# Group norm statistics from every second position row, and new step orders in a software-pipelined conv, attention and expert kernel

## The chip, the cores and the metric

The kernel runs on one core of one Trainium2 chip. The time is device microseconds (us) of one execution; the median of three runs is compared. Five engines work side by side: TensorE (PE in the profile, with its weight loads as PEld), VectorE (DVE), ScalarE (ACT), GpSimd (POOL) and SyncE (SP), which here only issues transfers. Each has one queue of instructions in a fixed order, and they meet at semaphores.

## The reference

The input is 32 images of 56 x 56 positions with 64 channels, float32.

```python
def reference(x, ...):
    x = x + relu(conv3x3(group_norm(x, 32 groups), soft_sign(kernel)))
    t = x as (32, 3136, 64)
    t = t + attention(layer_norm(t))      # 8 heads, softmax over positions for K, over 8 features for Q
    t = t + experts(layer_norm(t))        # 8 experts, the best 2 of each token, exact gelu
    return t as images
```

The change touches the group norm. It takes, for each image and each pair of neighbouring channels, mean and variance over all 56 x 56 positions:

```python
g = v.reshape(B, H, W, 32, 2)
m, s = mean(g, axis=(1, 2, 4)), var(g, axis=(1, 2, 4))
return (g - m) / sqrt(s + 1e-5)
```

## The kernel before

The 32 images are worked in 16 pairs; a pair fills the 128 partitions in most stages. The program runs in 18 turns. In each turn every engine goes once through a list of steps, and a step works on the pair of this turn or on that of one or two turns earlier (its "behind"). So three pairs are in work at a time: one is loaded, normalised and convolved; the one before goes through layer norm, attention, gating and the sorting of its tokens by their pair of experts; the one before that is written to DRAM, sorted. From turn 5 on, each turn also takes 12 blocks of 512 sorted tokens through their two experts (the steps whose names begin with `b_`). So turns 0 to 4 are early turns without blocks, turns 5 to 15 are full ones, and in the last two the pairs run out. A tail of blocks with two halves of their own follows.

**How a step finds its place.** `STEPS` and `BLOCK_STEPS` (L97 to L245) hold, for every step and every engine that has a part in it, a list of numbers, one for each instance. `program` sorts an engine's instances by these numbers modulo `SPAN` = 160.56, and the quotient adds to "behind". The numbers are only keys: an engine does its instances in that order, each as soon as its semaphores let it. PSUM banks of the stages ahead of the experts are dealt out in the order of TensorE's steps, four in turn, so a fill waits until the fill four places earlier has been read.

**Steps that the prediction names** (a pair's image is i, a part b):

- `clear` (SP) copies an empty block in DRAM over one that will be filled; in turn 1 each also clears two or three blocks of the expert classes. `raw_free` waits for transposes and then loads half of the next image (L641, L642); `tok` loads the pair's tokens; `b_ld` loads a block and its weights, after the block three places earlier has been stored.
- `tx` turns four rows of positions at a time: TensorE transposes `raw` (L994), ScalarE writes the result into `xpad` (L863). `raw` holds every image twice: partitions 64 to 127 as it is, partitions 0 to 63 shifted by one row of positions, so that a 3 x 3 kernel takes two of its rows in one product.
- `stats` (VectorE) takes BN_STATS of seven pieces of eight rows for each image (L1452), clears the border of `xpad` (L1456, L1457, L1459) and aggregates (L1460). `gs` multiplies the four statistics with the matrices `pair_mean` and `pair_diff` on TensorE (L998, L999), of which only rows 64 to 127 are filled; VectorE copies the result (L1464). `gs_end` makes scale and shift in 15 small dependent steps (L1479 to L1483, with the Newton steps L1254 to L1259). `norm` (ScalarE, L838) applies them in place, and `cv` convolves (L1007, 24 products a part).
- `yt` turns the convolution back (L1017) and VectorE adds it to the tokens `x_tok` (L1491). The `ln_` steps are the two layer norms. `k` and `qv` are the projections: for `qv` ScalarE takes V out (L845) and VectorE Q into `QT` (L1510), which frees the bank. `exp`, `kt`, `cx`, `m`, `qn`, `qb` and `out` are the attention: `cx` ends in `ctx_m` on VectorE (L1550), `m` is the product with it (L1055), `qn` divides Q on GpSimd (L771), `qb` transposes QT (L1036). `kmax` (L1526) comes once a turn.
- `gate_a` to `route_d` and `queue_a`, `queue_b` (VectorE) choose the experts and give every token its place. `sorted` (GpSimd) waits for `route_d`; the 49 steps `sc` scatter the tokens' rows to DRAM (L789).
- A block: `b_xt` transposes it in, `b_h0` and `b_h1` are its hidden layers (L1097, gelu L914), `b_y0` and `b_y1` the outputs (L1106), `b_ev` the bias, `b_yt` the way back (L1123) and VectorE's sum with weights (L1582 to L1588); `b_sc` scatters the result in four pieces (L795).

**Constants.** GpSimd makes them at the start, one after the other, each waiting for the one before (L729 to L763; the sign matrices at L740 to L746). TensorE's first instruction waits for `POOL_CONSTS` of them.

Of the kernel before, what the change touches and what calls it, by code (L numbers as in the profile page):

```python
# [17 lines left out]
NB = 7  # L18
# [55 lines left out]
for turn_ in range(FIRST_TURN, TURNS):  # L74
# [23 lines left out]
        sp=(0, 0, 17.24, 118.4, 121.84, 122.26, 122.68, 126.97, 127.07, 130.43, 131.23, 131.54, 131.8,))),  # L98
    ("tx", GROUPS_OF_ROWS, 0, dict(
        pe=(1.99, 6.42, 9.46, 9.62, 10.24, 10.34, 14.89, 23.93, 25.28, 25.61, 28.13, 31.41, 32.09, 33.21,),  # L100
        act=(11.16, 11.28, 11.41, 12.17, 12.42, 13.82, 15.49, 27.34, 30.95, 32.05, 32.54, 34.07, 34.22, 35.54,))),
    ("raw_free", ((0, 0), (0, 1), (1, 0), (1, 1)), 0, dict(
        sp=(15.52, 15.8, 15.93, 46.62,))),
    ("stats", tuple((i, k) for i in range(2) for k in range(4)), 0, dict(
        dve=(17.52, 25.99, 29.83, 34.98, 38.52, 42.94, 45.01, 46.91,))),
    ("gs", ((),), 0, dict(
        pe=(48.03,),
        act=(3.75,),
        dve=(49.74,))),
    ("gs_end", ((),), 0, dict(  # L110
        dve=(49.82,))),
    ("norm", tuple((r,) for r in range(4)), 0, dict(
        act=(55.26, 61.23, 78.96, 96.55,))),
    ("cv", CONV_BATCHES, 0, dict(
        pe=(57.29, 62.98, 82.72, 94.73, 103.22, 107.54, 129.95, 137.06,),
        act=(64.53, 68.79, 87.6, 105.73, 108.1, 112.45, 142.5, 150.85,))),
    ("tok", ((),), 0, dict(
        sp=(140.16,))),
    ("yt", BATCHES, 0, dict(
        pe=(151.55, 155.26, 156.93, 167.76, 171.89, 173.73, 178.35,),  # L120
        dve=(164.35, 165.43, 168.95, 169.94, 175.83, 177.45, 180.76,))),
    ("ln_m", tuple((0, b) for b in range(NB)), 1, dict(
        dve=(8.47, 9, 13.66, 14.2, 16.35, 21.81, 22.05,))),
    ("ln_x", tuple((0, b) for b in range(NB)), 1, dict(
        dve=(9.92, 12.05, 14.74, 19.13, 20.74, 22.89, 23.43,))),
    ("ln_sq", tuple((0, b) for b in range(NB)), 1, dict(
        act=(11.55, 14.87, 16.48, 20.33, 22.6, 24.63, 26.72,))),
    ("ln_v", tuple((0, b) for b in range(NB)), 1, dict(
        dve=(13.12, 15.81, 19.66, 21.28, 23.96, 25.36, 29.19,))),
    ("ln_r", ((0,),), 1, dict(  # L130
        dve=(30.35,))),
    ("ln_c", tuple((0, b) for b in range(NB)), 1, dict(
        dve=(33.26, 33.8, 34.34, 35.36, 41.4, 47.6, 48.64,))),
# [53 lines left out]
    ("gate_a", ((),), 1, dict(  # L187
        dve=(129.66,))),
    ("gate_e", ((),), 1, dict(
        act=(143.38,))),  # L190
    ("route_a", ((),), 1, dict(
        dve=(139.32,))),
    ("rt", ((),), 1, dict(
# [1463 lines left out]
```

## Time and profile before

| | |
|---|---|
| median of three runs | 3021.63 us (3019.34 to 3021.65) |
| the profiled execution | 3030.93 us |
| its span, first to last instruction | 3029.2 us |
| mean granted TensorE clock | 0.946 of full speed |
| PE, DVE, ACT, POOL busy | 2621.2, 2241.7, 1870.6, 1798.8 us |

The profiled execution is one execution with the hardware profiler on. Busy time is the time in which an engine had an instruction under way; "idle before" is the engine's gap ahead of an instruction, put down to what ended it. The granted clock is what the throttle let TensorE have, with 1.00 as 2.4 GHz and 0.5 as 1.2 GHz.

### The profile page before, as it was taken

To read this page: it belongs to the slowest core of one execution; us is meant where nothing else is said; L and a number is where in the kernel's file an instruction comes from. 1 tells how busy PE (TensorE), PEld (TensorE's weight loads), DVE (VectorE), ACT (ScalarE), POOL (GpSimd) and SP (SyncE) were. 2 spreads that over 40 slices of the span, in tenths; PEclk is the share of its full clock that TensorE was granted. 3 is DMA by queue.
4 is the path that set the end of the run, shared out by engine and by line. 5 is a ranking of instruction groups with operands and counts; after the bars stand their busy time and mean duration, and the time that the engine had idled before them with its cause. 6 is when DMAs were issued, how large, how long until landed. Compare 5 with 4: busy or idle time off the path is not lost.

```text
span 3029.2 us, 59798 instructions
## 1 busy us (share of the span) xinstructions
PE 2621.2 (87%) x19582; PEld 1461.8 (48%) x19582; DVE 2241.7 (74%) x5086; ACT 1870.6 (62%) x3378; POOL 1798.8 (59%) x1781
## 2 busy tenths in 40 slices
PE   3786786889999999999999999999999977659996
PEld 2454454545454545454555544454545443226664
DVE  3588888887878888787979797878888876324443
ACT  2254353456767677676766676767676755537774
POOL 0014354537575757575757667575757575767776
PEclk7897887989999999999999999999999997979998
DMA  7924142241625343443535252625352422236662
GB/s 152 220 97 113 47 111 79 88 141 54 179 77 167 90 153 105 138 122 124 134 100 157 87 155 58 184 63 166 91 159 76 135 71 64 83 105 183 174 165 72
DMA packets 358050, 358.84 MB, mean 118 GB/s; under 512 B 247403, under 2 KB 273142, under 8 KB 351920
## 3 DMA queue, kind: packets, MB, share of 16 engines
q1 hardware_dynamic: 305776, 276.21, 34.2%
q0 software_dynamic: 51968, 78.81, 7.8%
q8 instruction: 161, 2.64, 0.4%
q14 instruction: 145, 1.19, 0.1%
HBM read 268.47 MB, written 151.99 MB: 139 GB/s over the span
## 4 chain that ended last, share of the span: by engine, by line
DVE 33%; PE 31%; issue 13%; POOL 9%; ACT 9%; SPq 3%; DMA 1%; POOLq 0%; DVEq 0%; ACTq 0%
PE psum L1007 9%; POOL out L795 7%; PE psum L1097 3%; PE psum L1030 3%; ACT xpad L838 3%; PE psum L1076 2%; POOL rows L789 2%; PE psum L1060 2%; PE psum L1106 2%; DVE QT L1348 2%; ACT h_sb L914 1%; DVE lnv L1277 1%; PE psum L1022 1%; DVE y_w L1582 1%; ACT xpad L863 1%
## 5 line engine op out<-in xcount | busy, mean ns | idle before, releaser
L789 POOL DMA_INDIRECT rows<-R,place_at x784 | 797.9, 1018 | 394.6 <-issue 276.1
L795 POOL DMA_INDIRECT out<-o_sb,xb x624 | 648.0, 1039 | 436.0 <-DVE o_sb L1588 235.8
L1007 PE MATMUL psum<-xpad,conv_w 128*64 128x392 f32 x3072 | 535.7, 500 | 23.9 <-ACT xpad L838 23.6
L914 ACT ACTIVATE h_sb<-psum,wb 128x512 f32<-128x512 f32 x624 | 394.5, 684 | 178.9 <-PE psum L1097 163.1
L1007 PEld LDWEIGHTS psum<-xpad,conv_w 128*64 128x64 f32 x3072 | 218.5, 137 | 333.0 <-issue 332.4
L1097 PE MATMUL psum<-xts,wb 64*128 64x512 f32 x1248 | 360.9, 655 | 20.2 <-ACT h_sb L914 19.9
L1106 PE MATMUL psum<-h_sb,wb 128*64 128x512 f32 x1248 | 326.5, 619 | 23.5 <-ACT h_sb L914 18.2
L771 POOL TENSOR_TENSOR QT<-QT,q_sum 112x512 f32<-112x512 f32 x112 | 120.9, 1094 | 282.1 <-DVE q_sum L1535 281.6
L795 POOL DMA_INDIRECT out<-o_sb,xpad x216 | 219.8, 1018 | 83.8 <-issue 69.8
L1030 PE MATMUL psum<-WT,conv_y 128*112 128x256 f32 x896 | 226.8, 391 | 30.6 <-DVE QT L1510 23.1
L863 ACT COPY xpad<-psum 128x448 f32<-128x448 f32 x224 | 135.9, 650 | 135.7 <-PE psum L994 134.0
L994 PE MATMUL psum<-ident,raw 112*128 112x112 f32 x896 | 134.9, 295 | 96.9 <-DVE x_tok L1491 48.9
L845 ACT COPY vk<-psum 112x256 f32<-112x256 f32 x224 | 80.5, 371 | 215.5 <-PE psum L1030 213.9
L1030 PEld LDWEIGHTS psum<-WT,conv_y 128*112 128x112 f32 x896 | 156.8, 181 | 112.2 <-issue 42.9
L946 ACT ACTIVATE h_sb<-psum,R 128x256 f32<-128x256 f32 x432 | 163.4, 489 | 62.5 <-PE psum L1164 61.5
L994 PEld LDWEIGHTS psum<-ident,raw 112*128 112x128 f32 x896 | 106.4, 159 | 150.1 <-issue 82.3
L838 ACT ACTIVATE xpad<-xpad,gn 128x784 f32<-128x784 f32 (+2 forms) x160 | 159.4, 1028 | 9.8 <-DVE gn L1483 8.8
L1598 DVE TENSOR_SCALAR y_sb<-psum,R 128x256 f32<-128x256 f32 x108 | 47.3, 479 | 155.6 <-PE psum L1164 155.6
L1277 DVE TENSOR_REDUCE lnv<-ln_sq 128x7 f32<-128x448 f32 x224 | 137.5, 614 | 33.1 <-ACT ln_sq L828 29.1
L1097 PEld LDWEIGHTS psum<-xts,wb 64*128 64x128 f32 x1248 | 96.0, 188 | 123.0 <-issue 84.0
L920 ACT ACTIVATE y_sb<-psum,wb 128x512 f32<-128x512 f32 x156 | 106.4, 682 | 75.5 <-PE psum L1106 74.5
L1106 PEld LDWEIGHTS psum<-h_sb,wb 128*64 128x64 f32 x1248 | 71.9, 138 | 153.2 <-issue 101.5
(223 smaller groups left out, 5214.3 us busy)
## 6 DMA issues: line engine op xcount, KB each, us to landing
rows<-rows SPq DMA_DIRECT2D x236, 264.0 KB, 7.6
xb<-rows SPq DMA_DIRECT2D x156, 264.0 KB, 2.8
wb<-w_of SPq DMA_DIRECT2D x156, 258.5 KB, 3.3
R<-w_of SPq DMA_DIRECT2D x108, 258.5 KB, 2.9
x_tok<-in_x SPq DMA_DIRECT2D x16, 1568.0 KB, 6.6
raw<-in_x SPq DMA_DIRECT2D x32, 448.0 KB
xpad<-rows SPq DMA_DIRECT2D x108, 132.0 KB
raw<-in_x SPq DMA_DIRECT2D x32, 440.0 KB
```

The costliest lines, as they stand in the source:

```text
L789: pool.indirect_dma_start(rows[:, :], bass.IndirectOffsetOnAxis(ap=place_at[:, j:j + 1], axis=0), R[:, j, :], None) \
L795: pool.indirect_dma_start(out_rows, bass.IndirectOffsetOnAxis(ap=block_rows[:, t, COL_ID:COL_ID + 1].bitcast(U32), axis=0), tokens[:, t, : ...
L838: ins = act.activation(part, part, ACT.Identity, bias=shift[h, :], scale=scale[h, :])
L863: act.copy(dst, src[:, 0:448].rearrange("p (k r h) -> p r h k", k=4, h=2)) \
L914: act.activation(h_sb[:, e, q, :], psum[:, HB0 + e, :], ACT.Gelu, bias=w2b[:, i, e, 2 * C + q:2 * C + q + 1]).then_inc(S["h_ready"], 1)
L946: act.activation(h_sb[:, e, q, t], psum[:, HB0 + 2 * q + e, t], ACT.Gelu, bias=t_w2[:, k % TAIL_W, v, e, 2 * C + q:2 * C + q + 1]) \
L994: ins = pe.transpose(dst[:, TQ * r:TQ * r + TQ], raw[0:TQ, 4 * grp + r, :], ident[0:TQ, 0:TQ])
L1007: ins = pe.matmul(dst[64 * i:64 * i + 64, 0:CBL], conv_w[:, t, :], xpad[:, i, r0:r0 + CROWS, dx:dx + HW], start=(t == 0), stop=(t == 5))
L1030: ins = pe.matmul(dst[0:LC, 256 * c:256 * c + 256], t[:, o:o + LC], WT4[:, 0:2, :].rearrange("p w m -> p (w m)"), start=True, stop=True)
L1097: ins = pe.matmul(psum[:, HB0 + e, :], w1b[h, i, 128 * q:128 * q + 128], xts[h, i % 2, :], start=True, stop=True)
L1106: ins = pe.matmul(psum[64 * e:64 * e + 64, YB, :], w2b[:, i, e, C * q:C * q + C], h_sb[:, e, q, :], start=(q == 0), stop=(q == 1))
L1277: dve.tensor_reduce(var[:, js], ln_sq[:, :, :], AX.X, ALU.add).then_inc(S["var_dve"], 1)
```

## The change

Two things are changed.

*The statistics.* BN_STATS reads positions 1, 3, 5 and so on of each image in both partition halves, four pieces of seven rows instead of seven pieces of eight. As the lower half is shifted by one row, the two halves together hold every row of the image once. Four matrices, with the signs of a 2 x 2 table of (row half, channel of the pair), replace the two: the first gives the mean of the four parts' means and variances, the other three the signed sums of the means, whose squares are added to the variance. The matrices are made by 32 selects instead of 8. The border of `xpad` is cleared only for the first pair.

*The orders.* All lists of `STEPS` and `BLOCK_STEPS` have new numbers; `SPAN`, the number of steps and their "behind" stay, but for the few that cross the end of the turn: `route_d`, `sorted` and the first four `sc` now end one turn instead of beginning the next, and `yt` 2 on TensorE begins the next instead of ending one.

```diff
 STEPS = (
     ("clear", tuple((k,) for k in range(OPENED)), 0, dict(
-        sp=(0, 0, 17.24, 118.4, 121.84, 122.26, 122.68, 126.97, 127.07, 130.43, 131.23, 131.54, 131.8,))),
+        sp=(0, 66.89, 72.66, 80.69, 88.19, 94.91, 102.04, 103.42, 103.91, 104.39, 127.5, 155.27, 155.28,))),
...
     ("raw_free", ((0, 0), (0, 1), (1, 0), (1, 1)), 0, dict(
-        sp=(15.52, 15.8, 15.93, 46.62,))),
+        sp=(37.5, 38.23, 150, 153.65,))),
...
-    ("route_d", ((),), 2, dict(
-        dve=(0.41,))),
+    ("route_d", ((),), 1, dict(
+        dve=(158.89,))),
...
-    ("sorted", ((),), 2, dict(
-        pool=(2.8,))),
+    ("sorted", ((),), 1, dict(
+        pool=(136.95,))),
...
     ("b_ld", dict(
-        sp=(0.02, 5.06, 16.07, 18.26, 26.5, 45.55, 48.57, 114.22, 117.66, 121.94, 133.67, 156.57,))),
+        sp=(35.3, 36.77, 101.69, 101.86, 102.14, 155.57, 155.85, 156.33, 156.62, 156.66, 156.68, 157.45,))),
...
     ("b_sc", dict(
-        pool=(4.99, 15.46, 30.68, 44.83, 68.16, 79.67, 97.51, 115.38, 122.58, 129.79, 154.86, 159.11,))),
+        pool=(16.88, 23.48, 26.83, 53.25, 92.05, 101.03, 110.45, 114.06, 115.67, 128.71, 129.09, 135.62,))),
...
-            const(pool.memset(pair_mean[:, :], 0.0))
-            const(pool.memset(pair_diff[:, :], 0.0))
-            for m, signs in ((pair_mean, (0.5, 0.5)), (pair_diff, (0.5, -0.5))):
-                for half in range(2):
-                    for u in range(2):
-                        v = m[64:128, 64 * half:64 * half + 64].rearrange("p (g u) -> p g u", u=2)
-                        const(pool.affine_select(out=v, in_=v, compare_op=ALU.not_equal, fill=signs[u], base=-u,
-                                                 pattern=[[-2, 32], [0, 2]], channel_multiplier=1))
+            const(pool.memset(part_sums[:, :, :], 0.0))
+            for m, signs in enumerate(((1, 1, 1, 1), (1, -1, 1, -1), (1, 1, -1, -1), (1, -1, -1, 1))):
+                for rows_of in range(2):
+                    for half in range(2):
+                        for u in range(2):
+                            v = part_sums[64 * rows_of:64 * rows_of + 64, m, 64 * half:64 * half + 64] \
+                                .rearrange("p (g u) -> p g u", u=2)
+                            const(pool.affine_select(out=v, in_=v, compare_op=ALU.not_equal,
+                                                     fill=0.25 * signs[2 * rows_of + u], base=-u,
+                                                     pattern=[[-2, 32], [0, 2]], channel_multiplier=1))
...
                 elif name == "gs":
                     pe.wait_ge(*at("gn_dve", n, 4))
-                    pe.matmul(dst[:, 0:4], pair_mean[:, :], gn[:, 0:4], start=True, stop=True)
-                    ins = pe.matmul(dst[:, 4:8], pair_diff[:, :], gn[:, 0:4], start=True, stop=True)
+                    for m in range(4):
+                        ins = pe.matmul(dst[:, 4 * m:4 * m + 4], part_sums[:, m, :], gn[:, 0:4], start=True, stop=True)
...
                     if k < 3:
-                        for r in range(3 * k, min(3 * k + 3, NB)):
-                            ins = dve.bn_stats(bns[:, i, r, :], xpad[:, i, ROWS * r:ROWS * r + ROWS, 1:1 + HW])
+                        for r in ((0, 1), (2,), (3,))[k]:
+                            ins = dve.bn_stats(bns[:, i, r, :], xpad[:, i, 14 * r + 1:14 * r + 14:2, 1:1 + HW])
...
-                        dve.memset(xpad[:, i, :, 0:1], 0.0)
-                        dve.memset(xpad[:, i, :, PADW - 1:PADW], 0.0)
+                        if n == 0:
+                            dve.memset(xpad[:, i, :, 0:1], 0.0)
+                            dve.memset(xpad[:, i, :, PADW - 1:PADW], 0.0)
+                            dve.memset(xpad[:, i, HW:PADH, 1:1 + HW], 0.0)
                         dve.wait_ge(*at("gn_dve", n, 2 * i + 1))
-                        dve.memset(xpad[:, i, HW:PADH, 1:1 + HW], 0.0)
...
-                    done(dve.tensor_tensor(v, diffs[:, :, 0], diffs[:, :, 0], ALU.mult))
+                    done(dve.tensor_tensor(sq, signed, signed, ALU.mult))
+                    done(dve.tensor_reduce(v, sq, AX.X, ALU.add))
```

What the new keys make of TensorE's order at the two places that the prediction walks through (all of the work between, by name):

```
from gs to cv0, before: gs qv4.1 k5 qv5.0 k6 qv5.1 b_y04 qv6.0 qv6.1 b_y14 b_h05 cv0
                 after: gs qv4.1 b_y04 k5 k6 qv5.0 b_yt4 b_h05 qv5.1 qv6.0 qv6.1 b_y14 cv0
across the turn, before: ... yt1 b_h111 yt2 b_y011 b_y111 | b_xt0 b_h00 b_yt0 tx0.0 b_h10 b_xt1 b_y00 b_y10 tx0.1 b_h01
                  after: ... yt1 b_y111 | b_xt0 b_h00 yt2 b_yt0 tx0.0 b_h10 b_xt1 b_y00 b_y10 b_h01 tx0.1
```

(`qv4.1` is part 4, half 1; in `b_y04` and `b_h111` the first digit is the step's own, and the rest is the block's place in the turn, here 4 and 11.) GpSimd's order after begins, from `sorted` on, with seven `sc`, `b_sc` 0, three, `b_sc` 1, two, `b_sc` 2, eighteen, `b_sc` 3, five and the first `qn`; before it was two, `b_sc` 0, six, `b_sc` 1, four, `b_sc` 2, four, `b_sc` 3, eighteen, `b_sc` 4 and the first `qn`.

## Rows read from the trace of the kernel before

**Rows 1.** The page's head: busy time by engine, granted clock in 40 slices.

```profile
PE 2621.2 (87%) x19582; PEld 1461.8 (48%) x19582; DVE 2241.7 (74%) x5086; ACT 1870.6 (62%) x3378; POOL 1798.8 (59%) x1781
...
PEclk7897887989999999999999999999999997979998
```

**Rows 2.** Stretches, an early and a full turn, the tail: length, then PE, PEld, DVE, ACT, POOL.

```profile
230.00:364.00 134.00, 104.24 (x854) 67.83 (x854) 115.57 (x269) 57.83 (x106) 58.28 (x57) 0.84 0.30 88
982.00:1143.00 161.00, 152.22 (x1142) 80.86 (x1142) 134.07 (x305) 112.63 (x195) 107.00 (x106) 1.00 0.42 123
...
2727.00:3030.00 303.00, 264.10 (x2058) 172.35 (x2056) 128.53 (x267) 213.78 (x512) 219.78 (x216) 0.96 0.56 148
```

**Rows 3.** `kmax`, once a turn, in three stretches: duration ns, first and last start.

```profile
L1526 DVE TENSOR_REDUCE kred<-kst x4: 151/152/152, 153.1 to 556.8; 128x1 f32<-128x7 f32 x4
...
L1526 DVE TENSOR_REDUCE kred<-kst x2: 152/152/153, 1663.6 to 1824.8; 128x1 f32<-128x7 f32 x2
...
L1526 DVE TENSOR_REDUCE kred<-kst x2: 152/152/153, 1824.8 to 1989.2; 128x1 f32<-128x7 f32 x2
```

**Rows 4.** Waits of TensorE in ten full turns (821 to 2431): total, times, longest.

```profile
PE psum L1030 <- DVE QT L1510: 12.0, 10, 1.4
...
PE psum L1007 <- ACT xpad L838: 8.1, 10, 0.8
...
PE psum L994 <- DVE x_tok L1491: 6.1, 9, 0.8
```

**Rows 5.** BN_STATS over the whole run; then border memset and `gs_end` steps in time.

```profile
L1452 DVE BATCH_NORM_STATS2 bns<-xpad 128x6 f32<-128x448 f32 x224 | 126.2, 612 | 13.6 <-ACT xpad L863 13.5
...
53.20 0.11 DVE L1456 MEMSET xpad<- 128x57 f32 x1
...
55.00 0.16 DVE L1479 TENSOR_TENSOR gn<-gn 128x2 f32<-128x2 f32 x1
55.20 0.16 DVE L1480 SCALAR_TENSOR_TENSOR gn<-gn 128x2 f32<-128x2 f32 x1
```

**Rows 6.** The two products of `gs` in eleven turns, 660 to 2480.

```profile
L999 PE MATMUL psum<-gn,pair_diff 128*128 128x4 f32 x22 | 4.0, 253 | 0.0
L998 PE MATMUL psum<-gn,pair_mean 128*128 128x4 f32 x22 | 3.1, 211 | 0.0
```

**Rows 7.** The chain in a full turn: start, us, what (a hidden layer; two outputs).

```profile
1530.47 1.06 PE psum L1097 x4
...
1535.63 1.72 PE psum L1106 x8
```

**Rows 8.** The first 20 us in order of time: start, us, engine, line.

```profile
3.42 2.18 POOL L746 TENSOR_SCALAR_AFFINE_SELECT pair_mean<-pair_mean 64x64 f32<-64x64 f32 x4
...
10.35 0.10 POOL L763 MEMSET filler<- 128x1 int32 x1
...
12.21 5.09 PE L994 MATMUL psum<-ident,raw 112*128 112x112 f32 x28 [12.21 <-DMA raw<-in_x]
...
18.52 0.50 SPq L641 DMA_DIRECT2D raw<-in_x  x1
```

**Rows 9.** The chain into turn 1: start, us, what; and its copies in order of time.

```profile
108.27 17.80 DMA raw<-in_x
126.20 3.22 PE psum L994 x16
...
89.94 17.65 SPq L632 DMA_DIRECT2D rows<-rows  x21
```

**Rows 10.** GpSimd's scatters over the whole run.

```profile
L789 POOL DMA_INDIRECT rows<-R,place_at x784 | 797.9, 1018 | 394.6 <-issue 276.1 <-DVE cls L1393 108.3 <-DVE o_sb L1588 9.1
```

**Rows 11.** TensorE round `m` in the turn of 164.4 us and in the one before.

```profile
1845.50 0.57 PE L1036 MATMUL psum<-ident,QT 112*128 112x112 f32 x4 [0.70 <-POOL QT L771]
...
1851.02 0.46 PE L1055 MATMUL psum<-WT,ctx_m 128*128 128x128 f32 x2 [1.53 <-DVE ctx_m L1550]
...
1688.58 0.46 PE L1055 MATMUL psum<-WT,ctx_m 128*128 128x128 f32 x2 [1.30 <-DVE ctx_m L1550]
```

More of the change, by code:

```diff
@@ L108 @@
-        act=(3.75,),
-        dve=(49.74,))),
+        pe=(45.32,),
+        act=(14.69,),
+        dve=(50.35,))),
     ("gs_end", ((),), 0, dict(
-        dve=(49.82,))),
+        dve=(51.27,))),
     ("norm", tuple((r,) for r in range(4)), 0, dict(
-        act=(55.26, 61.23, 78.96, 96.55,))),
+        act=(60.84, 66.82, 76.61, 88.49,))),
     ("cv", CONV_BATCHES, 0, dict(
-        pe=(57.29, 62.98, 82.72, 94.73, 103.22, 107.54, 129.95, 137.06,),
-        act=(64.53, 68.79, 87.6, 105.73, 108.1, 112.45, 142.5, 150.85,))),
+        pe=(58.83, 62.2, 86.12, 100.6, 100.71, 106.32, 135.33, 141.46,),
@@ L149 @@
-        act=(63.65, 64.19, 70.02, 72.13, 72.31, 75.26, 75.84,))),
+        pe=(59.05, 61.75, 68.18, 69.25, 70.88, 73.04, 73.64,),
+        act=(67.98, 68.63, 69.95, 71.68, 72.9, 74.19, 75.22,))),
     ("ksum", ((),), 1, dict(
-        dve=(66.61,))),
+        dve=(77.65,))),
     ("cx", BATCHES, 1, dict(
-        pe=(67.91, 68.8, 70.59, 71.93, 74.16, 76.22, 77.29,),
-        dve=(69.13, 70.59, 72.08, 72.46, 77.35, 77.74, 78.12,))),
+        pe=(67.88, 70.5, 70.61, 72.99, 74.63, 76.9, 77.21,),
+        dve=(68.96, 70.3, 70.47, 71.24, 76.02, 77.42, 79.62,))),
@@ L187 @@
     ("gate_a", ((),), 1, dict(
-        dve=(129.66,))),
+        dve=(136.41,))),
     ("gate_e", ((),), 1, dict(
-        act=(143.38,))),
+        act=(142.85,))),
     ("route_a", ((),), 1, dict(
-        dve=(139.32,))),
+        dve=(140.81,))),
     ("rt", ((),), 1, dict(
-        pe=(144.5,))),
+        pe=(142.6,))),
     ("gate_b", ((),), 1, dict(
-        dve=(143.97,))),
+        dve=(142.05,))),
     ("route_b", ((),), 1, dict(
-        dve=(147,))),
+        dve=(146.94,))),
     ("route_c", ((),), 1, dict(
-        dve=(150.68,))),
@@ L201 @@
-    ("route_d", ((),), 2, dict(
-        dve=(0.41,))),
+        dve=(147.92,))),
+    ("route_d", ((),), 1, dict(
+        dve=(158.89,))),
     ("queue_a", ((),), 2, dict(
-        dve=(7.17,))),
+        dve=(5.36,))),
     ("qt", ((),), 2, dict(
-        pe=(20.06,))),
+        pe=(17.49,))),
     ("queue_b", ((),), 2, dict(
-        dve=(25.01,))),
+        dve=(27.41,))),
     ("ids", ((),), 1, dict(
-        pool=(109.03,))),
-    ("sorted", ((),), 2, dict(
-        pool=(2.8,))),
-    ("sc", tuple((j,) for j in range(J)), 2, dict(
-        pool=(3.32, 4.36, 9.63, 10.67, 11.71, 12.75, 13.79, 14.83, 20.1, 21.14, 22.18, 23.22, 34.06, 42.72,
-            43.76, 44.8, 45.84, 46.88, 47.92, 48.96, 50, 51.04, 52.08, 53.12, 54.16, 55.2, 56.24, 57.28, 58.32,
-            59.36, 60.42, 61.46, 62.5, 63.54, 73.57, 78.55, 87.62, 88.66, 89.7, 90.74, 91.78, 92.82, 101.8,
-            102.82, 103.83, 104.87, 105.91, 106.95, 107.99,))),
+        pool=(100.64,))),
@@ L218 @@
+    ("sorted", ((),), 1, dict(
+        pool=(136.95,))),
+    ("sc", tuple((j,) for j in range(J)), 1, dict(
+        pool=(142.34, 142.85, 143.76, 156.75, 162.78, 169.61, 170.45, 177.77, 181.62, 183.89, 185.7, 186.16,
[4 rows of a table added]
 )
@@ L374, in build_program @@
         step_id = sb("step_id", [128, 1], I32)
-        bns = sb("bns", [128, 2, NB, 6])
-        gn = sb("gn", [128, 20])
+        bns = sb("bns", [128, 2, 4, 6])
+        gn = sb("gn", [128, 28])
+        gn_v, gn_r, gn_s = gn[:, 20:22], gn[:, 22:24], gn[:, 24:26]
+        gn_q = sb("gn_q", [128, 2, 3])
         kst = sb("kst", [128, NB])
```

124 lines of the change are left out of this document (61 added, 63 removed), and 4 rows, old and new, of the table pool.

## The prediction

> **What bounds the kernel now.** I read the page's head first, then busy times by stretch, then the marker that tells one turn from the next, then the waits of TensorE, and last the chain through the start. TensorE is busy 87% of the span, VectorE 74%, and the granted clock, 0.946 on the whole, lies at its upper level only in the middle of the run [rows 1]. The stretches show three regimes [rows 2]. A turn without blocks takes 134 us and VectorE is busy 115.6 of them, TensorE 104.2 at a mean clock of 0.84. A full turn takes 161 us, and TensorE is busy 152.2 of them, VectorE 134.1, ScalarE 112.6, GpSimd 107.0. The tail, 303 us, holds nothing that the change touches. The one `kmax` of each turn gives the periods: 134.6 us early ((556.8 - 153.1) / 3) and 161.2 us in a full turn, 164.4 in one of them [rows 3]. From the first `kmax` to the last there are 15 periods: 4 early and 11 full ones.
>
> So a full turn is a TensorE turn with 161.2 - 152.2 = 9.0 us of idle time. Part of it has names, over ten turns: 1.20 us a turn for QT's eviction, 0.81 for `norm`, 0.61 for x_tok [rows 4]. An early turn is nearest to VectorE: 134.6 - 115.6 = 19 us over.
>
> **The change part by part.** *Statistics.* Fourteen BN_STATS a turn took 126.2 us in 224 pieces, 0.563 us each on the engine [rows 5], so 7.9 us. Eight remain, with 392 elements for 448. No row shows this shape or a step of two rows; by elements 0.493 us each, 3.9 in all. Were an instruction's cost fixed, it would be 0.563, 4.5 in all, and that is the worse end that I keep. The six border memsets at 0.11 us, which partly overlap what follows, give another 0.3 us; one more dependent step of `gs_end` costs 0.20 us, the pitch from 55.00 to 55.20 [rows 5]. VectorE: 7.9 - 3.9 + 0.3 - 0.2 = 4.1 us less a turn, 3.5 at the worse end. The column sums do not change: the two partition halves hold the image one row apart, so every second position in both halves meets each row once.
>
> *The sign matrices on TensorE.* Two products cost (3.1 + 4.0) / 11 = 0.65 us a turn in the 11 turns of that view [rows 6]; four cost 0.65 us more. They stand in TensorE's queue, and in a full turn nothing covers that: +0.65.
>
> *Early turns.* VectorE's 4.1 us lie in its queue among layer norm work, where the engine is hardly ever free. I count 4.0 for each of the 4 early periods: -16. Ends: 0, if the products it waits for do not come earlier, and -20, if the start and the first full turn gain the same.
>
> *Full turns.* VectorE has 27 us to spare, so its saving pays only where TensorE waits for it, and the orders decide. Three waits are addressed, each by work that now stands ahead of the waiting fill. Before `qv5.1` waits for the bank of `qv4.1`, which VectorE frees after `gs_end`, TensorE now also does `b_y04` and `b_h05` (0.86 and 1.06 us by the chain's rows, 1.72 for two and 1.06 for one [rows 7]), more than the 1.20 us of wait. Before `tx0.1` waits for x_tok it now does `b_h01` too, 1.06 against 0.61. And `gs_end` is shorter in its run-up while `b_yt4` joins the fills ahead of `cv0`, against 0.81. Together 2.62, less 0.65 for the products, 2.0 us a turn: 11 x -2.0 = -22. The ends: no wait falls and the products stay, 11 x 0.65 = +7; or all 9.0 us go, 11 x (0.65 - 9.0) = -92. I take -22, as it is the sum over named places, and the other idle time is mostly TensorE waiting for ScalarE, which has no less to do.
>
> Here the row and a rule part. Part of TensorE's idle time ends with VectorE [rows 4], so a lighter VectorE can shorten the turn. The Trainium skill (Perfetto Trace Analysis, "Identifying the Most-Contended Engine") tells to improve the engine with the highest occupancy first; in a full turn that is TensorE. By it alone VectorE's relief there is worth nothing and this term is the +7 of the worse end.
>
> *The start.* GpSimd makes the constants, and TensorE's first instruction waits for all of them. Eight selects become 32; four took 2.18 us [rows 8], 0.55 each, so 24 more cost 13 us (the one larger memset and the two that go are within 0.5). The last constant ended at 10.45 and ends near 23.5. The first transposes started at 12.21, 28 in 5.09 us; sixteen of them release SP's first `raw_free`, so this is ready at 23.5 + 2.9 = 26.4. SP got to it at 18.52 [rows 8], and all later loads and stores hang behind it: +8 us. Against that, SP's order in the second turn now has one `clear` step ahead of `raw_free`, where it had two: 17 of the 21 copies remain in front of the image. They were issued from 89.94 on, and the image landed at 126.20, while TensorE stood still for it [rows 9]. An equal share of these 36.3 us is 1.73 us a copy at the most, as the image's own loads are in it; the pace of issue, 17.65 / 21, is 0.84. I take 1.3, so 4 fewer are -5, between -3.4 and -6.9. The shorter statistics behind the landing give -1.5. Sum +1.5, taken as +1; ends -6 (the delay is hidden) and +8 (the copies were not what held the image).
>
> *Queues.* On SP the block loads now stand late in the turn, most of them behind the clears. Each waits for a stored block anyway, and those waits set when it goes. On GpSimd 35 scatters and 4 groups of four stores stand ahead of the first `qn`, where there were 34 and 5: 51 pieces for 54, and `qn` comes about 4 us earlier at 1.02 us and a gap of 0.3 each [rows 10]. `sorted` moves up behind the last `b_sc`, but still waits for `route_d`, so the scatters start when VectorE lets them. In the last turn 49 scatters and eight groups stand ahead of the ninth in both orders, so the way into the tail costs 0; ends +-5, four such pieces.
>
> Sum: +1 - 16 - 22 = -37 us. The profiled execution took 3030.9 us, 1.7 over its span, and would take 2993.9. It lies 9.3 over the median of the three runs, 3021.6, so against that: **2985 us**.
>
> **The rivals.** *TensorE alone sets the full turn* (the rule above, as a mechanism here: waits move from one fill to the next and their sum stays). For it: TensorE is 95% busy and its idle time is spread over a dozen places, most of them under 1 us. Against it: the three waits recur in every turn at one place. Time: +1 - 16 + 7 = -8, 3014.
>
> *The orders empty TensorE much further.* Half of the 9.0 us go: 11 x (0.65 - 4.5) = -42, with the rest -57, 2965; three quarters, 2940. For it: VectorE, ScalarE and GpSimd all have over 25 us of room. Against it: chains such as `cx`, ctx_m, `m` run through two engines with nothing between that the new order changes.
>
> *Slower: TensorE loses its clock once in every full turn.* The turn of 164.4 us is 3.2 longer, and its idle times round `m` show why: 0.70 us for QT, then 1.53 for ctx_m, after which it ran a few us at half the clock; a turn earlier 1.30 alone, and the clock stayed [rows 11]. It decides where a second wait joins that of `m` in every turn, say GpSimd late with `qn0`. Price 11 x 3.2 = +35, with no gain in the full turns +7, early turns and start -15: +27, 3049. For it: new orders leave less slack at places that were safe. Against it: `qn0` comes earlier. The Trainium skill (TensorE: Matmul & The Clock Gate, "What's actually happening") says that the engine's clock is throttled by default and that activity releases it; the half clock after these waits agrees.
>
> *It doesn't do what it says*: slots are only sorting keys here, and several lie closer than the work between them takes, so an order that looks good in keys may hold waits that they do not show. That is in the worse ends above.
>
> **How the numbers follow.** Forecast 0.55, own range 2955 to 3010; TensorE alone 0.15, half of it still faster; much further 0.12; slower 0.18. The range leaves out the far end of the third case (0.06) and the worse half of the last (0.10): 2935 to 3040. About 0.2%, 6 us, is what a measurement of this kernel can tell from no change. Faster: 0.55 + 0.07 + 0.12 = 0.74; same 0.08; slower 0.18.
>
> **What would show it.** BN_STATS x128 near 0.49 us; the first transposes near 23.5; the image of the second turn near 126.2 + 8 - 5 = 129; early periods near 130.6; full ones near 159.2 with no wait for QT at `qv5.1` and none for x_tok at `tx0.1`; the clock of a full turn at 1.00. Wrong if full periods stay at 161 or more, or if early turns do not shorten, as then the chain through TensorE holds them and not VectorE.

## The result, and the profile after

The changed kernel took 2970.64 us (2968.16 to 2971.64), the kernel before 3021.64 on the same chip: a ratio of 0.9825, 95% interval 0.9813 to 0.9836, so 51 us less. The profiled execution of after took 2968.16 us, 2.5 under its median, that of before 9.3 over its own; the two traces therefore differ by 62.8 us, 11.8 more than the medians. Of the 9.3, the one turn of 164.4 us [rows 3] can hold 3.2; where the rest lies is not known, so a difference of a few us against before is not shown by one trace.

The page's head of after, engines, as [rows 1]: TensorE and VectorE hold 88% and 74% of a span that is 2% shorter.

```profile
PE 2613.1 (88%) x19646; PEld 1464.4 (49%) x19646; DVE 2198.6 (74%) x4916; ACT 1866.9 (63%) x3378; POOL 1817.0 (61%) x1804
```

A full turn of after, columns as [rows 2]:

```profile
980.00:1137.00 157.00, 151.68 (x1142) 80.69 (x1139) 131.11 (x289) 112.25 (x194) 107.65 (x105) 1.00 0.43 125
```

`kmax` of after, as [rows 3]: the start and the four early periods, then the eleven late ones:

```profile
L1531 DVE TENSOR_REDUCE kred<-kst x5: 146/152/153, 149.7 to 669.1; 128x1 f32<-128x7 f32 x5
...
L1531 DVE TENSOR_REDUCE kred<-kst x12: 148/152/153, 669.1 to 2407.9; 128x1 f32<-128x7 f32 x12
```

And the same marker of before, cut at the same places:

```profile
L1526 DVE TENSOR_REDUCE kred<-kst x5: 151/152/152, 153.1 to 696.6; 128x1 f32<-128x7 f32 x5
...
L1526 DVE TENSOR_REDUCE kred<-kst x12: 151/152/153, 696.6 to 2466.6; 128x1 f32<-128x7 f32 x12
```

Differences of these ends split the gain. Start: 149.7 against 153.1, -3.4. Four early periods: 519.4 against 543.5, -24.1. Eleven late periods: 1738.8 against 1770.0, -31.2, or 158.1 us a turn where there were 160.9; in the middle of the run 158.3 against 161.2. From the last `kmax` to the end of the span: 558.5 against 562.6, -4.1. Together -62.8. The last two are only good as a sum, because `kmax` itself moved in VectorE's order.

The waits of TensorE in ten full turns of after (800 to 2383), as [rows 4]:

```profile
PE psum L1058 <- DVE ctx_m L1555: 11.6, 10, 1.2
PE psum L1010 <- ACT xpad L841: 10.8, 10, 1.1
PE psum L1100 <- ACT h_sb L917: 9.8, 12, 0.9
PE psum L1118 <- DVE y_w L1587: 9.5, 11, 1.7
...
PE psum L1039 <- DVE ctx_s L1552: 2.6, 10, 0.3
```

The nine rows of this view, five of them shown, sum to 55.0 us, 5.5 a turn. The same view of before has 15 rows that sum to 89.1, 8.9 a turn; QT (12.0) and x_tok (6.1) of [rows 4] are gone, and so are two waits for ScalarE that the prediction did not count on (0.4 us of the second is left), here as before had them:

```profile
PE psum L1051 <- ACT vk L850: 7.7, 10, 0.8
...
PE psum L1106 <- ACT h_sb L914: 5.9, 10, 0.6
```

xpad, the wait for `norm`, did not fall; it rose from 8.1 to 10.8. It stands at the second fill of `cv`, behind two `kt`, and not at `cv0`, which starts at once. So it does in before, where `cv0` starts at 1020.19 us without a wait and the second fill at 1026.66 after 0.81. In after:

```profile
988.48 4.12 PE L1010 MATMUL psum<-xpad,conv_w 128*64 128x392 f32 x24
...
995.02 4.17 PE L1010 MATMUL psum<-xpad,conv_w 128*64 128x392 f32 x24 [1.08 <-ACT xpad L841]
```

The wait for x_tok, too, stood elsewhere in before than the prediction has it: `tx0.1` and `b_h01` run without one, and `tx0.2`, behind them and a `yt`, waits:

```profile
966.58 0.60 PE L994 MATMUL psum<-ident,raw 112*128 112x112 f32 x4
967.11 1.13 PE L1097 MATMUL psum<-xts,wb 64*128 64x512 f32 x4
...
969.86 0.99 PE L994 MATMUL psum<-ident,raw 112*128 112x112 f32 x8 [0.66 <-DVE x_tok L1491]
```

The statistics and the products of the sign matrices over the whole run of after, as [rows 5, 6]:

```profile
L1455 DVE BATCH_NORM_STATS2 bns<-xpad 128x6 f32<-128x392 f32 x128 | 68.6, 560 | 12.1 <-ACT xpad L866 12.1
```

```profile
L1002 PE MATMUL psum<-gn,part_sums 128*128 128x4 f32 x128 | 15.9, 248 | 3.4 <-DVE gn L1464 3.4
```

BN_STATS takes 0.536 us of the engine each (68.6 / 128), 4.3 a turn.

The start of after in order of time, as [rows 8, 9]: the selects, the first transposes, the image of the second turn.

```profile
3.47 18.33 POOL L749 TENSOR_SCALAR_AFFINE_SELECT part_sums<-part_sums 64x64 f32<-64x64 f32 x32
...
24.39 4.89 PE L997 MATMUL psum<-ident,raw 112*128 112x112 f32 x28 [24.39 <-POOL filler L766]
...
27.75 0.33 SPq L643 DMA_DIRECT2D raw<-in_x  x1
...
96.44 13.32 SPq L634 DMA_DIRECT2D rows<-rows  x17
...
124.77 5.46 PE L997 MATMUL psum<-ident,raw 112*128 112x112 f32 x28 [8.53 <-DMA raw<-in_x]
```

The first transposes begin at 24.39 (forecast 23.5), SP's first `raw_free` comes 9.2 us later than in [rows 8] (forecast 8), and yet the second image is there at 124.77, 1.4 us earlier than in [rows 9] and not 3 us later.

### The profile page after: what moved, and what is told of

It is laid out like the page before. It is cut to its first block and busy times, and to the rows that moved or that the text cites. A ratio compares the mean times of both kernels' runs of the same rounds, so it can differ in the third digit from the quotient of the medians.

```text
span 2966.4 us, 59755 instructions
## 1 busy us (share of the span) xinstructions
PE 2613.1 (88%) x19646; PEld 1464.4 (49%) x19646; DVE 2198.6 (74%) x4916; ACT 1866.9 (63%) x3378; POOL 1817.0 (61%) x1804
## 5 line engine op out<-in xcount | busy, mean ns | idle before, releaser
L798 POOL DMA_INDIRECT out<-o_sb,xb x624 | 662.5, 1062 | 387.7 <-DVE o_sb L1593 213.6
L1010 PE MATMUL psum<-xpad,conv_w 128*64 128x392 f32 x3072 | 529.1, 496 | 27.9 <-ACT xpad L841 25.8
L1109 PE MATMUL psum<-h_sb,wb 128*64 128x512 f32 x1248 | 332.6, 622 | 7.5 <-ACT y_sb L923 5.4
L1280 DVE TENSOR_REDUCE lnv<-ln_sq 128x7 f32<-128x448 f32 x224 | 137.4, 613 | 30.6 <-ACT ln_sq L831 29.8
L1118 PE MATMUL psum<-ident,xb 128*128 128x128 f32 x624 | 102.4, 288 | 52.9 <-DMA xb<-rows 36.7
```

The lines of the kernel that those rows point to most:

```text
L798: pool.indirect_dma_start(out_rows, bass.IndirectOffsetOnAxis(ap=block_rows[:, t, COL_ID:COL_ID + 1].bitcast(U32), axis=0), tokens[:, t, : ...
L1010: ins = pe.matmul(dst[64 * i:64 * i + 64, 0:CBL], conv_w[:, t, :], xpad[:, i, r0:r0 + CROWS, dx:dx + HW], start=(t == 0), stop=(t == 5))
L1109: ins = pe.matmul(psum[64 * e:64 * e + 64, YB, :], w2b[:, i, e, C * q:C * q + C], h_sb[:, e, q, :], start=(q == 0), stop=(q == 1))
L1280: dve.tensor_reduce(var[:, js], ln_sq[:, :, :], AX.X, ALU.add).then_inc(S["var_dve"], 1)
```

## The experiments

Line numbers differ from kernel to kernel; the tiles name the places. All ratios are against the kernel before on the same chip; the changed kernel's is 0.9825. An average late period is the distance of the last 12 `kmax` over 11.

### The two halves apart

`e1_stats_only` is the changed code with every slot of the two tables as before; `e2_orders_only` is the code of before with the new tables.

```diff
 # e1: the code of after
-        pe=(2.86, 6.2, 6.21, 7.53, ...
+        pe=(1.99, 6.42, 9.46, 9.62, ...
 # e2: the code of before
-        pe=(1.99, 6.42, 9.46, 9.62, ...
+        pe=(2.86, 6.2, 6.21, 7.53, ...
```

> The lighter statistics and the sign matrices as changed, every engine's order as before. Theory (the orders carry the full turns, the lighter VectorE the early ones): start about +3 us (24 more selects, no fewer copies ahead of the second image), each of the 4 early periods -4, the 11 full periods unchanged within 0.6 us of 161.2 (a little up by the two added products): about 3008 us. Rival (VectorE's relief alone shortens the full turns): full periods 158.3 to 159.5, in all 2970 to 2985 us. Second rival (the products cost more than the relief gives): full periods over 162, 3018 us or more.

> The new orders with the statistics and constants as before. Theory (the orders take away the named waits of TensorE by themselves): full periods near 159, early ones -2 each, start -4 (fewer copies ahead of the second image, no added constants): about 2985 us. Rival (the orders need the lighter VectorE: with 14 BN_STATS the waits at the first `norm` or `qv` come back): full periods 161 or more, 3010 to 3025 us.

Measured: e1 3028.26 us, ratio 1.0014 (1.0005 to 1.0024); e2 2993.80 us, ratio 0.9903 (0.9887 to 0.9918). `kmax` and the longest waits of e1 (ten turns, 812 to 2430):

```profile
L1530 DVE TENSOR_REDUCE kred<-kst x5: 152/154/154, 153.5 to 689.0; 128x1 f32<-128x7 f32 x5
...
L1530 DVE TENSOR_REDUCE kred<-kst x12: 151/152/154, 689.0 to 2465.5; 128x1 f32<-128x7 f32 x12
```

```profile
PE psum L1038 <- POOL QT L773: 19.6, 10, 2.0
...
PE psum L1032 <- DVE QT L1514: 5.9, 10, 0.6
```

The same two of e2 (waits 800 to 2406):

```profile
L1527 DVE TENSOR_REDUCE kred<-kst x5: 152/152/154, 143.3 to 675.5; 128x1 f32<-128x7 f32 x5
...
L1527 DVE TENSOR_REDUCE kred<-kst x12: 152/153/154, 675.5 to 2437.1; 128x1 f32<-128x7 f32 x12
```

```profile
PE psum L1008 <- ACT xpad L839: 10.8, 10, 1.1
PE psum L995 <- DVE queue L1427: 9.3, 10, 0.9
...
PE psum L1031 <- DVE QT L1511: 9.1, 20, 0.7
PE psum L1023 <- DVE QT L1511: 5.4, 10, 0.5
```

The four kernels make a table of two by two:

| | start (first `kmax`) | 4 early periods | average late period |
|---|---|---|---|
| before | 153.1 | 543.5 | 160.9 |
| statistics alone (e1) | 153.5 | 535.5 | 161.5 |
| orders alone (e2) | 143.3 | 532.2 | 160.1 |
| both (after) | 149.7 | 519.4 | 158.1 |

Alone, the statistics make the late periods 0.6 us longer and the orders make them 0.8 shorter; together they take 2.8. In the steady turns, free of the one of 164.4 us, it is 161.2 before, 161.5 or 162.5 in e1, 160.6 in e2 and 158.3 in after. So neither half carries the gain of the full turns: it needs both. In e1 VectorE's relief halves the wait for QT's eviction (12.0 to 5.9), and the time goes into a new wait: TensorE, early at the transposes of QT, stands 1.96 us a turn for GpSimd's multiplication (the wait for ctx_m behind it falls from 1.32 to 0.13). In e2 the new orders leave TensorE waiting for VectorE, 0.93 us a turn for `queue` and 1.45 for QT, 2.4 in all; in after, with the lighter VectorE, both are absent. That is about the 2.1 us between the late periods of e2 and after (160.14 and 158.07). The theory's 159 for e2 was too good, its 161.2 for e1 near.

### GpSimd's and VectorE's order by themselves

`e5_old_pool` is after with GpSimd's slots of before; `e6_only_pool` is e1 with GpSimd's new slots; `e7_only_dve` is e1 with VectorE's.

```diff
 # e5: after; e6 has the reverse on e1, e7 the like for dve
     ("qn", BATCHES, 1, dict(
...
-        pool=(60.85, 60.86, 60.88, 64.75, 65.81, 85.75, 88.98,))),
+        pool=(68.8, 69.44, 70.57, 71.71, 77.46, 83.8, 86.49,))),
```

> The changed kernel with GpSimd's steps alone in the order of before (its multiplications of QT behind three more scatters and stores). Theory (GpSimd's earlier multiplications are needed for the gain of the full turns, since with the lighter statistics and the old orders TensorE waited 1.96 us a turn for GpSimd's QT and lost its clock in some turns): the wait for QT from GpSimd comes back, full periods 159.2 to 160.5, in all 2980 to 2995 us. Rival (the orders of TensorE and VectorE carry it, GpSimd has room): full periods 158.3 to 158.6, 2969 to 2974 us.

> The lighter statistics as changed, the orders of before on TensorE, VectorE, ScalarE and SP, and the new order on GpSimd alone. With no new order at all the same kernel had full periods of 161.5 and 162.5 us in turn, 1.96 us a turn of TensorE's wait for GpSimd's QT, and 3028 us. Theory (GpSimd's late QT is what ate VectorE's relief): that wait falls to the 1.2 us that ctx_m costs anyway, full periods 160.4 to 160.9 with the clock at 1.00, in all 3010 to 3018 us. Rival (the relief cannot reach TensorE through the old orders of TensorE and VectorE whatever GpSimd does): full periods 161.5 or more, 3024 to 3032 us.

> The lighter statistics as changed, the orders of before on TensorE, ScalarE, GpSimd and SP, and the new order on VectorE alone. Theory (GpSimd holds the step that follows, so VectorE's order alone shortens no full turn): full periods 161.5 or more, the wait for GpSimd's QT stays at 1.5 us a turn or more, early turns 0 to -2 us each, in all 3020 to 3032 us. Rival (VectorE's order carries the gain of the full turns): full periods 160 or less, 3005 us or less.

Measured: e5 3038.42 us, ratio 1.0049 (1.0036 to 1.0063), slower than before; e6 3013.17 us, 0.9962 (0.9949 to 0.9976); e7 3212.76 us, 1.0618 (1.0595 to 1.0641). `kmax` of e5, then its longest waits (820 to 2430), then TensorE and the clock in short stretches round one of them:

```profile
L1447 DVE TENSOR_REDUCE kred<-kst x12: 151/152/153, 676.1 to 2478.5; 128x1 f32<-128x7 f32 x12
```

```profile
PE psum L955 <- POOL QT L690: 24.8, 10, 2.5
PE psum L1034 <- DMA xb<-rows: 23.9, 10, 3.5
```

```profile
1517.26 0.98 PE L955 MATMUL psum<-ident,QT 112*128 112x112 f32 x4 [2.48 <-POOL QT L690]
```

```profile
1515.00:1520.00 5.00, 2.74 (x8) 1.17 (x8) 2.41 (x5) 1.93 (x4) 4.49 (x5) 0.70 0.04 13
1520.00:1524.00 4.00, 4.00 (x44) 3.68 (x42) 0.81 (x4) 3.56 (x6) 1.79 (x2) 0.52 0.07 21
1524.00:1528.00 4.00, 4.00 (x18) 1.68 (x18) 2.90 (x6) 1.67 (x3) 2.01 (x2) 1.00 0.00 0
```

With GpSimd's old order the late periods average 163.9 us, 5.8 more than in after. The wait for GpSimd's QT is back at 2.48 us, and behind it the clock falls: 0.70 in the five microseconds with the wait, 0.52 in the next four, in which TensorE works without a gap at about the lower of its levels, 1.2 GHz, and 1.00 after that. The Trainium skill (TensorE: Matmul & The Clock Gate, "What's actually happening") has the throttled clock as the default state, which activity releases; these rows agree. A second wait, 2.39 us a turn for rows of blocks, also comes with GpSimd's old order alone: the rows are scattered by GpSimd, and a block is loaded after GpSimd has stored an earlier one; which of the two was late was not taken apart. The size was well over what the theory expected.

e6's `kmax` and its first wait (812 to 2420):

```profile
L1447 DVE TENSOR_REDUCE kred<-kst x12: 146/152/153, 690.1 to 2455.1; 128x1 f32<-128x7 f32 x12
```

```profile
PE psum L974 <- DVE ctx_m L1471: 14.6, 10, 1.5
```

GpSimd's new order takes the wait for its QT away, and the late periods go from 161.5 to 160.5, as expected. That leaves 2.4 us to the 158.1 of after for the orders of the other four engines. VectorE's alone does not give them: e7's late periods average 173.9 us. Both hypotheses missed that size; its two longest waits (850 to 2600) are for VectorE's `y_w` and for rows of blocks, and why they grew was not followed up:

```profile
PE psum L1034 <- DVE y_w L1503: 34.8, 20, 2.5
PE psum L1034 <- DMA xb<-rows: 27.3, 10, 4.5
```

One wait, though, VectorE's order does take away by itself. In e1 and e6 TensorE still stands 6.0 us in ten turns for x_tok at `tx`; in e7 it does not. In before VectorE adds that part of x_tok at 969.19 us, behind the small steps of `queue_a` (from 965.50 on); in after at 937.50, ahead of them (from 938.03 on), and in e7 ahead of them too. The waits for vk and for h_sb at the outputs stay in e1, e6 and e7 (7.7, and 5.9 to 7.0), and they are gone in e2 and, but for 0.4, with GpSimd's or SP's old order (e5, e9); so they went by TensorE's order or ScalarE's.

For the rest the orders fit each other and not the kernel one by one. TensorE's or ScalarE's alone were not tried: read off the orders, the engines would wait for each other in a ring, which no run shows.

### The places that the prediction named

`e10_qt_order` puts `b_y04` and `b_h05` behind `qv5.1` again, `e11_xtok_order` puts `b_h01` behind `tx0.1`; all else is after.

```diff
 # e10, TensorE's slots of b_h0 and b_y0
-        pe=(0.13, 6.18, 13.36, 24.24, 33.11, 50.24, ...
+        pe=(0.13, 6.18, 13.36, 24.24, 33.11, 54.21, ...
...
-        pe=(6.02, 13.74, 22.34, 30.09, 47.62, ...
+        pe=(6.02, 13.74, 22.34, 30.09, 54.2, ...
 # e11, TensorE's slots of b_h0
-        pe=(0.13, 6.18, 13.36, ...
+        pe=(0.13, 6.205, 13.36, ...
```

> The changed kernel with one place of TensorE's order undone: `b_y04` and `b_h05` stand behind `qv5.1` again, where the changed kernel has them ahead of it. Theory of the prediction (they cover the wait for QT's eviction): a wait for QT of 0.6 to 1.2 us a turn comes back at `qv5.1`, full periods 158.8 to 159.5, in all 2976 to 2984 us. Rival (the lighter VectorE has taken that wait away by itself, or the idle time goes elsewhere): full periods 158.1 to 158.5, 2969 to 2974 us.

> The changed kernel with another place of TensorE's order undone: `b_h01` stands behind `tx0.1` again, where the changed kernel has it ahead. Theory of the prediction (it covers the wait for x_tok): a wait of 0.6 us a turn comes back at `tx0.1`, full periods 158.7 to 159.0, in all 2975 to 2980 us. Rival (the wait moves to the next fill and the sum stays, or it is not there any more): full periods 158.1 to 158.5, 2969 to 2973 us.

Measured: e10 2973.15 us, ratio 0.9826 (0.9812 to 0.9839); e11 2973.44 us, 0.9824 (0.9811 to 0.9838): both as the changed kernel. Four of the waits of e10 (800 to 2383):

```profile
PE psum L1039 <- DVE ctx_s L1552: 12.5, 10, 1.4
PE psum L1058 <- DVE ctx_m L1555: 11.6, 10, 1.2
...
PE psum L1010 <- ACT xpad L841: 1.6, 10, 0.2
PE psum L1033 <- DVE QT L1515: 1.4, 9, 0.2
```

Undone, the order brings 0.14 us a turn for QT where before had 1.20. The wait for xpad falls from 10.8 to 1.6, and the wait for ctx_s rises from 2.6 to 12.5. All waits of e10 sum to 53.5 us, those of after to 55.0, and the middle periods are 158.4. The idle time moved and the turn did not: the first `qb`, which waits for ctx_s, begins 28.0 us after `gs` in both. By that it is the work that ends with ctx_s, and not TensorE's own fills, that sets when TensorE goes on there.

Why xpad's wait fell is in ScalarE's order. It begins `norm` once it has copied V of `qv5.0`, here in after, then in e10:

```profile
983.41 0.37 ACT L848 COPY vk<-psum 112x256 f32<-112x256 f32 x1 [3.20 <-PE psum L1033]
```

```profile
985.47 0.37 ACT L848 COPY vk<-psum 112x256 f32<-112x256 f32 x1 [1.99 <-PE psum L1033]
```

`gs` began at 977.89 and 981.16, so the copy comes 5.5 us after it in after and 4.3 in e10: `b_y04`, put ahead of `qv5.0` to cover one wait, makes another.

In e11 no wait for x_tok comes back at all; the periods are 158.4 to 158.5. It could not: `b_h01` stood ahead of the waiting fill, `tx0.2`, in before already.

### The price of a product

`e8_gs8` does the four products of `gs` twice over into the same columns.

```diff
-                    for m in range(4):
+                    for m in (0, 1, 2, 3, 0, 1, 2, 3):
```

> The changed kernel with the four products of the sign matrices done twice over (eight products into the same 16 columns). It prices the term of +0.65 us a turn for two added products. Four products took 0.95 us a turn in the changed kernel's trace. Theory (they stand in TensorE's queue and nothing covers them): four more add 0.95 us to each full turn, full periods 159.2 to 159.3, in all 2979 to 2983 us. Rival (the idle time behind them, 1.08 us for the first `norm`, takes them up or grows by them): full periods 158.3 to 158.6 and 2970 to 2974 us if it takes them up, 160 and 2990 us if the chain through the statistics grows too.

Measured: 2983.92 us, ratio 0.9864 (0.9849 to 0.988). Its late `kmax`:

```profile
L1531 DVE TENSOR_REDUCE kred<-kst x12: 152/152/153, 678.3 to 2425.8; 128x1 f32<-128x7 f32 x12
```

The late periods average 158.9 us, 0.8 more for four products: 0.2 each. Nothing covers them, as expected; the time of one on the engine, 0.24 us (0.95 / 4), is paid nearly in full. In the four early periods they cost more than that: these sum to 526.0 us (678.3 - 152.3), against 519.4 to 521.3 in after, e3, e4 and e9 to e12, which is 1.2 to 1.7 a turn. So the way through the statistics, on which the products lie, is part of what holds an early turn, and the prediction charged early turns nothing for them.

### The start

`e3_late_consts` makes the sign matrices last; `e9_old_sp` has SP's slots of before; `e4_image_first` puts the second image's loads ahead of the 17 clearing copies; `e12_both` is e3 and e4 together.

```diff
 # e3: the 33 instructions move behind the other constants
-            pe.wait_ge(S["consts_pool"], POOL_CONSTS)
+            pe.wait_ge(S["consts_pool"], POOL_CONSTS - 33)
...
+                    if isinstance(n, int) and n == 0:
+                        pe.wait_ge(S["consts_pool"], POOL_CONSTS)
                     pe.wait_ge(*at("gn_dve", n, 4))
 # e4: SP's first `clear`; the first image's own loads are issued ahead of all steps
-        sp=(0, 66.89, 72.66, ...
+        sp=(38.3, 66.89, 72.66, ...
 # e9: SP's slots
-        sp=(0, 66.89, 72.66, 80.69, ...
+        sp=(0, 0, 17.24, 118.4, ...
```

> The changed kernel with the sign matrices made last among GpSimd's constants; TensorE, VectorE and SP start on the other constants, and only the first image's `gs` waits for the sign matrices. The first transposes start near 12 us where they started at 24.4. Theory (in the changed kernel the delay of the constants is hidden behind the transfers of the startup): the second image lands within 2 us of 124.8, in all 2968 to 2971 us. Rival (the delay is on the path, as the term of +8 us in the prediction has it): the image lands 6 to 8 us earlier and the whole takes 2962 to 2965 us.

> The changed kernel with SP's steps alone in the order of before (21 clearing copies ahead of the second image where the changed kernel has 17; the block loads earlier in the turn). With the orders alone changed the image landed 9.4 us earlier than before, against the prediction's -5 for four copies. Theory (the copies ahead of the image are that gain, 2.3 us each): the second image lands 8 to 10 us later than the 124.8 of the changed kernel, the full periods stay within 0.3 of 158.3, in all 2977 to 2982 us. Rival (the copies do not hold the first turn, as its token work ends as late): the image lands later, but the first `kmax` comes within 3 us of 149.4, in all 2969 to 2974 us. Second rival (the early block loads of the old order cost the full turns): full periods over 159, 2983 us or more.

> The changed kernel with the second turn's image issued ahead of all of the 17 clearing copies that stood before it on SP; the copies follow behind the image. Theory (1.3 us a copy, part of it the transfers of the table that also stand ahead): the image lands 5 to 20 us earlier, but then the first turn's own work on TensorE and VectorE holds the second one, so the whole gains 5 to 9 us: 2961 to 2966 us. Rival (the copies do not hold the image, the table's stores do): the image lands within 2 us of 124.8 and the whole takes 2969 to 2972 us. Second rival (the copies now collide with later loads): slower than 2973 us.

> The changed kernel with the sign matrices made last, as in the run that took 2960.8 us, and with the second image's loads ahead of all clearing copies. Theory (the first turn's image and token chains are now nearly even, so that one earlier image gains little): the first `kmax` near 137 to 139, in all 2957 to 2961 us. Rival (without the constants' delay the image is what holds the first turn): first `kmax` near 133, 2952 to 2956 us.

Measured: e3 2960.81 us, ratio 0.9793 (0.9779 to 0.9806); e9 2979.64 us, 0.9847 (0.9833 to 0.986); e4 2970.80 us, 0.9826 (0.9813 to 0.9839); e12 2961.69 us, 0.9789 (0.9776 to 0.9803). First e3, whose first transposes begin at 11.93: the second image and the first `kmax`:

```profile
115.83 4.44 PE L996 MATMUL psum<-ident,raw 112*128 112x112 f32 x28 [10.85 <-DMA raw<-in_x]
```

```profile
L1532 DVE TENSOR_REDUCE kred<-kst x16: 144/152/154, 139.2 to 2399.6; 128x1 f32<-128x7 f32 x16
```

Then e9, the second image; then e4, where the image is there at 118.39, the first `kmax`:

```profile
132.40 2.85 PE L913 MATMUL psum<-ident,raw 112*128 112x112 f32 x14 [17.31 <-DMA raw<-in_x]
```

```profile
L1531 DVE TENSOR_REDUCE kred<-kst x16: 147/152/154, 148.4 to 2408.0; 128x1 f32<-128x7 f32 x16
```

The theory that the constants' delay is hidden fell: without it the second image is there 8.9 us earlier, the first `kmax` 10.5 earlier, and the whole takes 0.32% less, some 10 us. With SP's old order (e9) the image lands 7.6 us later (132.40 against 124.77), the first `kmax` comes at 156.3, and the whole takes 0.22% more. The 7.6 are not the price of the four copies: in e9 the first copy is issued at 99.89 and not at 96.44, and where the start is the same as in after, the image lands at 128.60 (e10) and 128.31 (e11). From the issue of the first copy to the image it is 32.5 to 36.3 us in the five traces with 21 copies (before, e1, e6, e7, e9) and 28.3 to 30.4 in the seven with 17 (after, e2, e3, e5, e8, e10, e11), 33.7 and 29.8 on average. So four copies cost 3.9, about 1 us each. Beyond that it ends: in e4 the image comes 6.4 us earlier and the first `kmax` only 1.3, less than it differs among after, e10 and e11 (149.7 to 152.0), with no gain in the whole, and e12 adds nothing to e3 either. So with 17 copies ahead of it the image is no longer what holds the first turn alone. e3, a move of 33 instructions, is faster than both kernels.

## Why the prediction was right or wrong

The forecast was 2985 us, and 2970.64 is 14 us under it, inside the range. All four parts came out lower than forecast. Below they are read from the two traces, which differ by 11.8 us more than the medians, so in all the misses look larger by about that much.

*Statistics, VectorE's load.* BN_STATS came out at 0.536 us, not 0.493: neither by elements nor fixed, and nearer the worse end. The relief was nearly as sized: VectorE's busy time in ten full turns is 1338.99 of 1610 before and 1296.61 of 1618 in e1, 4.2 us less a turn of 161 to 162, and under the new orders 1358.62 in e2 and 1322.16 in after, 3.6 less; forecast 4.1.

*The products.* +0.65 a turn was too much in full turns; by e8 two products cost 0.4.

*Early turns, -16 against -24.1.* The step that VectorE's 4.1 us come back one for one failed. Alone they gave 2.0 a turn (543.5 to 535.5 in four), on top of the new orders 3.2 (532.2 to 519.4). The orders, which I had priced at nothing here, give 2.8 a turn by themselves (e2). The total was missed by 8 us, with its parts in the wrong place.

*Full turns, -22 against -31.2.* The failed step is "each by work that now stands ahead of the waiting fill". Each of the three waits went another way.

- x_tok's wait went, but it stood at `tx0.2` and not at `tx0.1`, and `b_h01` was ahead of it in before already. VectorE's new order took it away: e7 is without it, e1 and e6 keep it, and `b_h01` put back (e11) does not bring it.
- xpad's stood at the second `cv` and not at `cv0`, so the fills ahead of `cv0` could not cover it. It grew by 0.3 us a turn in after and in e2 alike, and fell to 0.16 when `b_y04` and `b_h05` were put back (e10).
- QT's went for the most part without them: with `b_y04` and `b_h05` put back, 0.14 us a turn of 1.20 returns, and with them in place but the old statistics (e2) there are 1.45 a turn of waits for QT. The lighter VectorE took it, together with the wait for `queue` that the new orders bring (2.4 in all in e2, absent in after), once GpSimd's order does not put its own QT in the way (e1, e5, e6).

The idle time that went was 3.4 us a turn (8.9 to 5.5), against 2.62 counted. Of it 1.3 are waits for vk and for h_sb at the outputs, which the text had set aside as ScalarE's and sure to stay; the new orders took them. That the size came near is thus in part luck.

*The rule on the busiest engine.* In a full turn of after TensorE is busy 151.68 of 157 us, VectorE 131.11. The Trainium skill (Perfetto Trace Analysis, "Identifying the Most-Contended Engine") would have the engine with the highest occupancy improved first. Taken on TensorE's busy time, as the prediction took it, this leaves VectorE's relief worth nothing there, and the runs disagree: from e2 to after only the statistics and two more products change, and a late period is 2.1 us shorter. The same section of the Trainium skill judges TensorE's headroom by its weight loads instead, here 80.69 of 157 us, 51%, which leaves VectorE the fullest engine with 84%. That reading agrees with the step from e2 to after, but not with that from before to e1, where the same relief made a late period 0.6 longer.

*The rival "TensorE alone sets the full turn"* was wrong on the total, and right as a mechanism in e10: waits moved from one fill to the next with their sum nearly unchanged. *"Slower"* was a real danger: e5 is that case, decided where I had put it, at GpSimd's QT ahead of `m`, and at 5.8 us a turn, the wait for the blocks' rows within it, dearer than the 3.2 that I had priced. What spared the change is GpSimd's new order, of which the point given against this rival, the earlier `qn0`, is a part. *"Much further"*, half the idle time, is nearly as close as the forecast on the idle time, 3.4 of 8.9, and its 2965 us is nearer to the measured time than 2985.

*The start, +1 against -3.4.* By e3 the constants cost 10.5 us of the first `kmax`, not 8. Four copies cost 3.9 by the average above, within the 3.4 to 6.9 given. For the lighter statistics 1.5 were allowed; e3, which has them while the sign matrices no longer hold up the start, is 4.1 earlier than e2 (143.3 to 139.2). What the prediction had at nothing is the rest of the new orders: e2 brings the first `kmax` 9.8 us earlier, of which the copies explain about 4. The other 6 were not taken apart, and some of them may belong to the one trace of before: its image took 36.3 us from the first copy, where the other four with 21 copies took 32.5 to 33.7. That the sum missed by only 4.4 is terms of opposite sign at work, 10.5 - 3.9 - 4.1 - 5.9 = -3.4.

*The end, 0 against -4.1.* This is the marker: the product of ctx_m, further down the turn, has 530 us behind it in both.

```profile
L1558 DVE SCALAR_TENSOR_TENSOR ctx_m<-psum,kred,mix_bv x16: 350/351/352, 173.4 to 2498.9; 128x128 f32<-128x128 f32 x16
```

```profile
L1563 DVE SCALAR_TENSOR_TENSOR ctx_m<-psum,kred,mix_bv x16: 350/351/352, 169.3 to 2435.6; 128x128 f32<-128x128 f32 x16
```

From the last one to the end it is 530.3 us before (3029.2 - 2498.9) and 530.8 after (2966.4 - 2435.6). The clock of a full turn is 1.00, as said.

What stays open is how the remaining 2.4 us of the full turns, beyond GpSimd's order, divide among those of TensorE, VectorE, ScalarE and SP. SP has none of it (e9's middle periods are 158.3). Of the waits, x_tok's went by VectorE's order and those for vk and h_sb by TensorE's or ScalarE's, but what each is worth in the period was not parted.

## What to carry to other kernels

A wait that ends last tells who is late, not that work put in front of it will shorten the turn: find the very fill at which it stands, then put the work back and see whether the period moves, since idle time can wander from fill to fill with its sum nearly unchanged. Before costing a lighter engine or a new order by itself, ask which third engine would be next to be late; here each half alone was worth under 1 us a turn or a loss, and both together 2.8. And constants that only a late step needs belong behind those that the first instruction waits for.

## What the runs showed that I had not expected

A single wait of 2.48 us cost TensorE its clock, 0.70 and 0.52 of it granted in the nine microseconds around it (e5). One engine's new order alone, VectorE's, made the kernel 6% slower (e7). Two fills put ahead of one wait, for QT, bought 0.14 us a turn there and cost 0.92 at another, for xpad, by way of ScalarE's copy of V (e10).
